# Criss-cross attention on one core: values loaded in pairs of units, ten units ahead

### Which function is being tuned?

```python
q = jnp.einsum('oc,bchw->bohw', Wq, x) + bq[None, :, None, None]   # 64 channels
k = jnp.einsum('oc,bchw->bohw', Wk, x) + bk[None, :, None, None]   # 64 channels
v = jnp.einsum('oc,bchw->bohw', Wv, x) + bv[None, :, None, None]   # 512 channels
e_h = jnp.einsum('bchw,bcgw->bhwg', q, k)
e_h = jnp.where(eye[None], NEG_INF, e_h)                           # eye over h, g
e_w = jnp.einsum('bchw,bchv->bhwv', q, k)
attn = jax.nn.softmax(jnp.concatenate([e_h, e_w], axis=-1), axis=-1)
a_h, a_w = attn[..., :H], attn[..., H:]
out_h = jnp.einsum('bcgw,bhwg->bchw', v, a_h)
out_w = jnp.einsum('bchv,bhwv->bchw', v, a_w)
return gamma[0] * (out_h + out_w) + x
```

### What does the change do?

For all images but the last, the values of two neighbouring units come in one transfer of 384 KB into two neighbouring slots. It is asked for at the step ten units ahead of the first of the two, once both slots are free, and both units wait for the same semaphore. SP does nothing for an odd unit. A transfer of column units reads 4 KB in a row for each partition in place of 2 KB; one of row units still moves pieces of 512 bytes. The loads of the last image stay as they are, with counts of their own.

```diff
-    AHEAD = SLOTS - 1
+    AHEAD = SLOTS - 2
...
+        def pair(s):
+            part = ring_a[0:H, s * R * P:(s + 2) * R * P] if s < SPLIT else \
+                ring_b[0:H, (s - SPLIT) * R * P:(s - SPLIT + 2) * R * P].bitcast(F32)
+            return part.rearrange("p (r c) -> p r c", r=2 * R)
...
-            if m < LAST:
-                return m // SLOTS + 1
-            return (LAST // SLOTS if slot_of(m) < SLOTS else 0) + (m - LAST) // DEEP + 1
+            return m // SLOTS + 1 if m < LAST else (m - LAST) // DEEP + 1
...
+        pair_in = [sem(f"pair_in{j}") for j in range(SLOTS // 2)]
...
                 elif m >= LAST:
                     sp.wait_ge(att_mm, LAST)
+                elif m % 2:
+
+                    return
                 elif m >= SLOTS:
-                    sp.wait_ge(att_mm, m - SLOTS + 1)
+                    sp.wait_ge(att_mm, m - SLOTS + 2)
+                lines = slice(u * R, (u + (1 if m >= LAST else 2)) * R)
                 v = values[b, ct].rearrange("(h w) c -> h w c", w=W)
                 if rows:
-                    src = v[u * R:(u + 1) * R, :, :].rearrange("r w c -> w r c")
+                    src = v[lines, :, :].rearrange("r w c -> w r c")
                 else:
-                    src = v[:, u * R:(u + 1) * R, :]
-                sp.dma_start(ring(s), src).then_inc(v_in[s], 16)
+                    src = v[:, lines, :]
+                if m < LAST:
+                    sp.dma_start(pair(s), src).then_inc(pair_in[s // 2], 16)
+                else:
+                    sp.dma_start(ring(s), src).then_inc(v_in[s], 16)
...
-                pe.wait_ge(v_in[s], loads_of(m) * 16)
+                pe.wait_ge(pair_in[s // 2] if m < LAST else v_in[s], loads_of(m) * 16)
```

### What does the profiler show before the change?

The page is one execution under the profiler, slowest core; times in us unless marked ns, Lnnn a source line. Parts: engine busy times, 40 slices in busy tenths (PEclk is TensorE's granted clock), DMA queues, the critical chain, the costliest instruction groups (busy, mean ns, idle before and its releaser), DMA issues.

```text
span 3881.8 us, 68736 instructions
## 1 busy us (share of the span) xinstructions
PE 3834.3 (99%) x27552; PEld 3533.7 (91%) x27552; DVE 2081.7 (54%) x3210; ACT 1121.9 (29%) x1842; POOL 592.6 (15%) x492
## 2 busy tenths in 40 slices
PE   9999999999999999999999999999999999999699
PEld 7888999989999899998999999999999989999699
DVE  2247544674446644476444764447544575446655
ACT  3245211451115511154111641117311263113400
POOL 0024000340004200061000600007000160002400
PEclk9999999999999999999999999999999999999899
DMA  6536699877997589975999759996599965998499
GB/s 197 165 112 208 193 315 309 248 216 217 313 314 246 178 255 310 304 256 164 272 302 298 243 163 272 303 326 230 157 285 306 327 208 159 298 327 274 143 304 286
DMA packets 1002423, 970.72 MB, mean 250 GB/s; under 512 B 55808, under 2 KB 822400, under 8 KB 1002112
## 3 DMA queue, kind: packets, MB, share of 16 engines
q1 hardware_dynamic: 928720, 893.44, 77.5%
q10 hardware_dynamic: 73392, 72.88, 6.1%
HBM read 634.76 MB, written 331.35 MB: 249 GB/s over the span
## 4 chain that ended last, share of the span: by engine, by line
PE 95%; DMA 2%; SPq 1%; ACT 1%; POOL 1%; DVE 0%; issue 0%; POOLq 0%; DVEq 0%
PE ps L417 40%; PE ps L502 34%; PE ps L428 10%; PE ps L456 3%; PE ps L467 3%; PE ps L482 2%; PE ps L492 2%; PE ps L510 1%; DMA ring_b<-values 1%; SPq L306 1%; POOL e_row L885 0%; POOL e_col L885 0%; DMA ring_a<-values 0%; DMA values<-v_out 0%; ACT ring_a L611 0%; ACT e_row L631 0%
## 5 line engine op out<-in xcount | busy, mean ns | idle before, releaser
L417 PE MATMUL ps<-w_hi,x_hi 128*128 128x512 f32 x1712 | 688.4, 402 | 0.0
L713 DVE COPY v_out<-ps 128x512 f32<-128x512 f32 x288 | 198.3, 689 | 908.1 <-PE ps L417 707.6
L417 PE MATMUL ps<-w_hi,x_lo 128*128 128x512 f32 x1712 | 672.7, 393 | 0.0
L417 PE MATMUL ps<-w_lo,x_hi 128*128 128x512 f32 x1712 | 670.8, 392 | 0.0
L579 ACT ACTIVATE v_out<-ps 128x512 f32<-128x512 f32 x288 | 171.2, 594 | 1541.2 <-PE ps L417 922.6
L787 DVE SCALAR_TENSOR_TENSOR sums<-ps,gamma_bv,sums 128x384 f32<-128x384 f32 x768 | 460.8, 615 | 275.3 <-PE ps L502 275.3
L784 DVE TENSOR_TENSOR sums<-ps,sums 128x384 f32<-128x384 f32 x768 | 419.3, 556 | 267.1 <-PE ps L502 264.0
L502 PE MATMUL ps<-e_row,ring_a 96*128 96x96 f32 x3840 | 450.2, 276 | 2.8 <-DVE sums L787 2.2
L502 PE MATMUL ps<-e_col,ring_a 96*128 96x96 f32 x3840 | 446.2, 275 | 0.0
L502 PEld LDWEIGHTS ps<-e_row,ring_a 96*128 96x128 f32 x3840 | 442.3, 193 | 3.3 <-issue 2.3
L502 PEld LDWEIGHTS ps<-e_col,ring_a 96*128 96x128 f32 x3840 | 438.6, 192 | 0.1
(11 more groups left out here) (98 smaller groups left out, 5654.9 us busy)
## 6 DMA issues: line engine op xcount, KB each, us to landing
ring_a<-values SPq DMA_DIRECT2D x960, 192.0 KB, 6.4
values<-v_out SPq DMA_DIRECT2D x576, 256.0 KB, 4.0
sums<-x_dram SPq DMA_DIRECT2D x384, 384.0 KB, 7.5
out_dram<-sums SPq DMA_DIRECT2D x384, 384.0 KB, 5.7
ring_b<-values SPq DMA_DIRECT2D x478, 192.0 KB, 6.5
x_in<-x_dram ACTq DMA_DIRECT2D x139, 512.0 KB, 7.6
x_in<-x_dram SPq DMA_DIRECT2D x75, 512.0 KB, 4.6
ring_a<-x_dram SPq DMA_DIRECT2D x74, 512.0 KB, 4.6
```

The costliest lines, as they stand in the source:

```text
L417: mm = nc.tensor.matmul(ps[:, V_BANK + t, 0:C], v[p][:, k, t * P:(t + 1) * P], w[:, k, :], start=(i == 0), stop=(i == V_STEPS - 1))
L713: nc.vector.tensor_copy(v_out[1][:, :], ps[:, V_BANK + 1, 0:C]).then_inc(v_kept[1], 1)
```

### How fast was the old version?

| what | before |
| --- | --- |
| timed runs, median (lowest to highest) | 3888.7 us (3888.68 to 3889.59) |
| profiled execution: its time, its span | 3883.69 us, 3881.8 us |
| TensorE busy in the span | 3834.3 us (99%) |
| TensorE's granted clock, mean | 0.994 |
| DMA, mean over the span | 250 GB/s |
| chain that ended last | PE 95%, DMA 2%, SPq 1%, ACT 1%, POOL 1% |
| 960 loads of values into ring_a, 192 KB each: median from issue to landing | 6.4 us |
| 478 loads of values into ring_b, 192 KB each: the same | 6.5 us |
| 384 loads of x into the sums, 384 KB each: the same | 7.5 us |

### Did it help?

Slower: a run takes 1.1% more time than it did.

The changed kernel took 3935.11 us (median of 4 runs, 3920.52 to 3945.63) against 3889.14 us of the kernel before in the same comparison: 1.0111 times as long, interval 1.009 to 1.0131. On a second chip it was 1.0073 times (1.0049 to 1.0098). The change is slower. The predicted 3888 us and its range up to 3900 us both missed.

The account below looks back on a forecast made before the run. TensorE, busy for 99% of the span, was taken to bound the kernel. Small waits growing by 1 to 2 us, against part of 8.4 us coming back, gave a net of 1 us less: 3888 us, between 3878 and 3900 us.

Parts of the forecast that it names:

- TensorE bounds the kernel and no matmul moves: Whole kernel: TensorE is busy for 99% of the span, and the change adds or removes no matmul.
- no new steady wait follows: Value loads: no new steady wait expected; likeliest the small waits grow by 1 to 2 us in all.
- both leads: Loads ten units ahead have 15.8 us, or 8.9 us at an image's end, against a median landing of 7.5 us.
- the change relieves the sync engine's queue by halving the issues for values: Queue that also gives out the stores: issues for values fall from nine to four and a half in a period.
- about 10 us is the most that better loading can return: Whole kernel: 2.1 us of waits for values and some 8.4 us in one image, together 0.27% of the time.
- 8.4 us of it: One image took 478.78 us where its neighbours took 470.4 us, laid to a late transfer; part was expected back.
- The way to the other side: Where DMA engines are full, larger transfers miss units by 1 to 2 us: 3900 us; chance of over 0.2% slower 0.28.

Follow-up runs that it names:

- the last comparison: The changed kernel with half of the x for the third and fourth channel groups and of the kept keys and queries not loaded: 3873.48 us against 3888.01 us.

### Why was the prediction wrong?

**The main cause.** Pairs of values, asked for ten units ahead, reach TensorE too late where the sync engine's queue is held up by other transfers: in the column phases that also load x into the sums, and behind the loads of keys and queries at an image's end. TensorE's waits for values in the first seven images rose from 2.1 to 14.2 us (10.6 us in a second trace), and its clock fell after the longer ones. In the profiled runs 12.3 us of the 36.9 us lost are idle time and 24.6 us are the same 27552 matmuls taking longer. With half of that x and of those keys and queries not loaded, and the pairs left as they are, the kernel took 3873.48 us, under the 3888.01 us of the kernel before beside it, and never waited for values.

**That TensorE bounds the kernel and no matmul moves: right.** Nine units take 8.01 us before and after. So the loss could only come from waits, and from the clock behind them.

**That no new steady wait follows, since both leads hold in the median: this step failed.** It set 15.8 us, or 8.9 us at an image's end, against a median landing of 7.5 us. The median is right: 384 KB of values land in 7.5 and 7.3 us. But the lead was counted as if a load were asked for on time. In the two places the sync engine, which gives out its transfers in one fixed order, is held up by its own issues: one issue of a pair took 8.43 us and the next, of keys and queries, 3.64 us. The pair behind them was asked for when 8.45 us to landing were no longer there. A median over all loads says nothing of these few, and the waits for them, with the slow matmuls behind, are the loss.

**That the change relieves the sync engine's queue by halving the issues for values: not so where it matters.** There are half as many issues for values, and between 420 and 3500 us all issues of the sync engine together took 1597 us in place of 1756. But while an issue of a pair takes about 0.5 us in the median, one in each image took 6.1 to 8.4 us, where none for a single unit took over 2.8 us in the kernel before. With less other traffic the longest issue of a pair was 2.56 us, so the stall comes from the pair and that traffic together. Of the packets of the column units it is the size that doubled; their number fell, and with it that of all packets, from 1002423 to 959409. Bytes didn't fall and the rate didn't rise: 248 GB/s over the span against 250.

**That about 10 us is the most that better loading can return: not tested, and 8.4 us of it were read wrongly.** The kernel with less traffic ran 14.5 us under the one before, but it moves fewer bytes. The image of the kernel before that took 8.4 us too long was put down to a late transfer, as if loads could bring that back. The transfer was a store of new values, and behind it TensorE waited 2.20 us for VectorE's sums; for values it waited 0.85 us in that image. The store, in the chain of the kernel before:

```profile
2103.71 13.23 DMA values<-v_out
```

**The way to the other side that the prediction gave, a missed unit once an image for 12 us together: the mechanism was right, its size was not.** It was priced at 3900 us and judged no likelier than a gain. Idle time grew by 12.3 us, about the 12 us that it allowed. The missing term, put at nothing, is the clock: after waits of 0.91 and 2.06 us close together the granted clock of the next 10 us was 0.61, and three units and a block took 3.9 us more than usual. Over the span that term is twice the added idle time, and in a second trace of the same kernel as much as it (8.3 and 8.6 us). It could have been read ahead: the image of the kernel before that took 8.4 us too long had only 3.05 us of TensorE idle, and right behind its wait of 2.20 us the granted clock was 0.56:

```profile
2120.00:2130.00 10.00, 10.00 (x44) 9.40 (x43) 3.53 (x7) 0.00 (x0) 0.00 (x0) 0.56 1.16 269
```

The Trainium skill, page "TensorE: Matmul & The Clock Gate", Part 1, describes two clock states and says that activity releases the lower one; the trace agrees in that the clock is 1.00 in the 10 us ahead of the waits of 0.91 and 2.06 us, 0.88 and 0.61 in the next two stretches, and 1.00 again in the one after.

**What is shared out, and what is open.** Single transfers asked for ten units ahead, in place of eleven, were 1.0028 times as long as the kernel before, so the later request alone is the smaller part of the loss. Two transfers of 192 KB asked for together, each with a semaphore of its own, were 1.006 times as long: the later request and asking for two at once together make over half of the loss. The changed kernel was 1.0111 times on the first chip and 1.0073 on the second. The intervals are too wide to say what landing together adds. Four more slots, and pairs fourteen units ahead, ended the waits for values between 420 and 3580 us but left 1.0029 times, where single transfers with four more slots had 1.0016, not clearly less. TensorE now waited 9.5 us for the sums, some of it behind a load of x that took 13.48 us. The longer ring thus moved part of the wait to other transfers. The Trainium skill, page "DMA: Bandwidth & Descriptors", section "Issuing engines are not separate DMA queues", says that transfers of all issuing engines share the same 16 DMA engines and interleave; this agrees, as that load of x, asked for by ScalarE, took its 13.48 us beside values asked for by the sync engine, against a median of 8.4 us for such loads. What holds the sync engine's issues up, and why the long one is always that of the same pair, stays open: the DMA share passes 1 in the kernels that wait and in the one that doesn't.

### What carries over to other kernels?

Where TensorE is 99% busy, hold a change of its loads against the worst stretch of the trace, not against the median landing: look for long issues, and for issues without a break, in the queue that gives out the loads, and count the lead from the issue as it really comes. A DMA share above 1 doesn't mark these stretches by itself: the kernel before had 1.17 over 10 us without a wait. Price each wait of a microsecond or two with the clock that follows it; here that was one to two times the idle time. Fewer and larger transfers brought nothing here, as the bytes stayed the same; fewer bytes in the crowded stretches did.

### What did the runs show that was not expected?

- Two waits of 0.91 and 2.06 us, with 2.16 us of matmuls between them, were followed by a granted clock of 0.61 over the next 10 us.
- A ring of sixteen slots for single transfers, fifteen units ahead, was no faster than twelve: 1.0016 times (0.9999 to 1.0033).
- A single issue on the sync engine's queue took between 0.30 and 8.43 us for the same 384 KB, and the longest was that of the same pair in every image.
- The scatter of a kernel's runs went with this traffic and not with pairs alone: 25 us for pairs, but 23.1 us too for the kernel before in the last comparison (3877.73 to 3900.79), and 2.07 us (3872.71 to 3874.78) for pairs with half of that x and of those keys and queries.
